# Weights handed over transposed and packed, the query fold taken in blocks: a gated cross-attention and FFN kernel on one core

**Profiler page.** How to read it: one execution, slowest core, us unless ns; L and a number is a source line. 1 busy time by engine, 2 the same in 40 slices (tenths; PEclk the granted TensorE clock), 3 DMA queues, 4 the chain that set the end, 5 groups by cost and what they waited for, 6 DMA issues and landing times.

```text
span 214.2 us, 6270 instructions
## 1 busy us (share of the span) xinstructions
PE 197.0 (92%) x2526; PEld 172.3 (80%) x2526; DVE 174.2 (81%) x408; ACT 104.6 (49%) x191; POOL 72.2 (34%) x152
## 2 busy tenths in 40 slices
PE   7599999899999999989999989999999999999850
PEld 5487978779799997878899978898888898888720
DVE  4866299999986899998698699685866698989995
ACT  2465576557546355225636655627642533724120
POOL 3830010012999829899200130010000112644262
PEclk9999999999999999999999999999999999999995
DMA  6999993419027442000000540000400400010001
GB/s 167 259 269 294 298 277 95 101 33 266 3 48 219 127 123 63 0 3 3 3 3 3 155 94 3 0 0 8 101 3 3 101 10 19 3 49 29 24 24 49
DMA packets 21716, 17.86 MB, mean 83 GB/s; under 512 B 5524, under 2 KB 19896, under 8 KB 21688
## 3 DMA queue, kind: packets, MB, share of 16 engines
q1 hardware_dynamic: 21688, 17.46, 31.4%
HBM read 12.15 MB, written 1.05 MB: 62 GB/s over the span
## 4 chain that ended last, share of the span: by engine, by line
PE 50%; DVE 37%; issue 8%; POOL 2%; ACT 2%; POOLq 0%; DVEq 0%
PE ps L1346 7%; DVE row_max L1034 6%; PE ps L1333 5%; PE ps L1314 4%; PE ps L1335 4%; DVE q_split L1028 4%; PE ps L1182 4%; PE ps L1184 4%; PE ps L1183 4%; DVE q_split L1026 3%; DVE bn L949 3%; PE ps L1426 3%; PE ps L1356 2%; PE ps L1437 2%; PE ps L1231 2%
## 5 line engine op out<-in xcount | busy, mean ns | idle before, releaser
L912 ACT ACTIVATE probs<-ps 128x512 f32<-128x512 f32 x64 | 36.3, 595 | 29.8 <-PE ps L1335 29.1
L818 POOL TENSOR_SCALAR var_eps<-mean_var 128x1 f32<-128x1 f32 (+1 forms) x29 | 7.1, 245 | 121.3 <-DVE mean_var L950 121.2
L1034 DVE TENSOR_REDUCE row_max<-ps 128x2 f32<-128x512 f32 x64 | 42.7, 682 | 1.9 <-PE ps L1314 1.5
L1346 PE MATMUL ps<-kv,probs 128*64 128x65 f32 x1024 | 34.3, 223 | 0.0
L1346 PEld LDWEIGHTS ps<-kv,probs 128*64 128x64 f32 x1024 | 31.6, 137 | 3.1 <-issue 2.2
L1333 PE MATMUL ps<-q_hi,kv_lo 128*128 128x512 f32 x64 | 27.6, 431 | 0.0
L1314 PE MATMUL ps<-kv_hi,q_split 128*128 128x256 f32 x128 | 26.2, 296 | 0.6 <-DVE q_split L1028 0.6
L1335 PE MATMUL ps<-q_split,kv_hi 128*128 128x512 f32 x64 | 25.2, 394 | 0.0
L1314 PEld LDWEIGHTS ps<-kv_hi,q_split 128*128 128x128 f32 x128 | 20.6, 189 | 3.8 <-issue 1.2
L1182 PE MATMUL ps<-xT_lo,A_hi 128*128 128x256 f32 x64 | 18.6, 291 | 0.3
L1182 PE MATMUL ps<-B_lo,ctxT_hi 128*128 128x256 f32 x64 | 18.5, 289 | 0.0
(11 more groups left out here) (151 smaller groups left out, 431.1 us busy)
## 6 DMA issues: line engine op xcount, KB each, us to landing
q_hi<-q_split SPq DMA_DIRECT2D x16, 256.0 KB, 4.5
wq<-in_L_xattn_Wq SPq DMA_DIRECT2D x4, 512.0 KB, 8.5
wo<-in_L_xattn_Wo SPq DMA_DIRECT2D x2, 1024.0 KB, 10.8
w_rest<-in_L_ffn_d_w SPq DMA_DIRECT2D x2, 1024.0 KB, 5.4
wkcq<-in_L_xattn_w_kc_q SPq DMA_DIRECT2D x8, 192.0 KB, 4.3
out_x<-fin SPq DMA_DIRECT2D x8, 128.0 KB
wqr<-in_L_xattn_W_qr SPq DMA_DIRECT2D x4, 192.0 KB, 5.4
x<-in_x SPq DMA_DIRECT2D x8, 64.0 KB, 5.6
```

The lines of the kernel that those rows point to most:

```text
L912: act.activation(probs[:, n % PROBS_BUFS, lb, :], bank(e), ACT.Exp).then_inc(free[place[e]], 1)
L1034: dve.reduce_max(row_max[:, s % 2, 2 * j:2 * j + 2], bank(e).rearrange("p (h l) -> p h l", h=2), AX.X).then_inc(free[place[e]], 1)
L1346: ins = pe.matmul(bank(e)[q:q + 64, hh * (DC + 1):(hh + 1) * (DC + 1)], probs[:, n % PROBS_BUFS, lb, hh * P + q:hh * P + q + 64], kv1[:, k ...
```

**Timings so far.**

- runs: 216.02, 217.71, 218.82 us, median 217.71
- span of the profiled execution: 214.2 us
- time of the profiled execution beside its span: not given apart; its span lies 3.5 us under the median
- TensorE busy: 197.0 us (92%)
- VectorE busy: 174.2 us (81%)
- ScalarE, GpSimd busy: 104.6 and 72.2 us
- HBM read: 12.15 MB

**Reference program.**

```
xn  = layernorm(x)
kv  = rope(ctx)                                       # 4 x 256 x 64
q_r = ((xn @ Wq.T) per head @ w_kc_q[h]) @ W_qr[h]    # K=128, DCQ=192, R=64
k_r = kv @ W_kr[h]
ctx_c = softmax(q_r @ k_r.T) @ kv
x   = x + tanh(g_xattn) * (concat_h(ctx_c @ w_kc_kv[h].T) @ Wo.T)
# gated FFN on y = layernorm(x)
thought = layernorm(y)[last row] @ agg_w + agg_b
4 times: thought += gelu(layernorm(thought) @ d1_w + d1_b) @ d2_w + d2_b
out = y + sigmoid(y @ gate_w + gate_b) * (thought @ bc_w + bc_b)
x   = x + tanh(g_ffn) * layernorm(out)
```

**Patch.** The program that prepares the inputs (`laid_out`) hands over every tensor in the layout of its SBUF tile, one contiguous run per partition and load, and `W_kr`, `w_kc_q` and `Wo` already transposed. The small vectors come as columns, the broadcast rows in two loads. The steps `wkrT`, `wkcqT`, `woT`, `foldAT` and `vecT` are gone. `foldA` multiplies 64-column blocks of `wq` (as weights) with `qk` and gives A directly. The rings lose the removed steps; `qrT` moves to the score ring. `w_rest` lies beyond the staged weights now, and its first load waits for nothing; in exchange GpSimd waits for `foldB` before it writes `d2_parts`. The wait of the second FFN weight's load for the first eight parts stands on SP ahead of the third `q_hi` load. All orders in `SLOTS` are new; among other things, the statistics of all units stand earlier on VectorE, `f_pre` and `f_norm` of all units stand behind the last `smax`, and `out` of units 4 and 5 stands behind the last `smax` on TensorE (before, both stood ahead of it).

```diff
 RINGS = {
-    "max_ring": ("wkrT", "qk", "foldAT", "smax"),
-    "score_ring": ("wkcqT", "woT", "st"),
-    "ctx_ring": ("qrT", "foldB", "pv"),
-    "misc_ring": ("kvT", "xT", "vecT", "foldA", "gq", "shiftT", "ctxT", "out", "yT", "gate", "thoughtT", "agg",
+    "max_ring": ("qk", "smax"),
+    "score_ring": ("qrT", "st"),
+    "ctx_ring": ("foldB", "pv"),
+    "misc_ring": ("kvT", "xT", "foldA", "gq", "shiftT", "ctxT", "out", "yT", "gate", "thoughtT", "agg",
...
-                if name == "load_wkcq":
-                    _, g, i = e
-                    two = slice(HG * g + 2 * i, HG * g + 2 * i + 2)
-                    sp.dma_start(wkcq[:, two, :], t["L0_xattn_w_kc_q"].rearrange("h k q -> k h q")[:, two, :]
-                                 ).then_inc(wkcq_in[2 * g + i], 16)
...
+                if name in ("load_wqr", "load_wkcqT", "load_wq"):
+                    g = e[1]
+                    hs = slice(HG * g, HG * (g + 1))
+                    if name == "load_wqr":
+                        sp.dma_start(wqr[:, hs], t["wqr"][:, hs]).then_inc(wqr_in[g], 16)
+                    if name == "load_wkcqT":
+                        sp.dma_start(wkcqT[:, hs], t["wkcqT"][:, hs]).then_inc(wkcqT_in[g], 16)
+                    if name == "load_wq":
+                        sp.dma_start(wq[:, hs, :], t["wq"][:, hs, :]).then_inc(wq_in[g], 16)
...
-                if e == ("st", 0, 0, 0):
-
-                    filled(sp, ("foldA", NG - 1))
-                    filled(sp, ("foldB", NG - 1))
-                    sp.dma_start(w_rest[:, :].rearrange("p (b n) -> p b n", b=KB),
-                                 t["L0_ffn_d1_w"].rearrange("(b p) n -> p b n", p=P)).then_inc(d1_in, 16)
+                if name == "load_w1":
+                    sp.dma_start(w_rest[:, :], t["d1_w"]).then_inc(d1_in, 16)
                     sp.dma_start(row_pick[:, :], t["row_pick"]).then_inc(row_pick_in, 16)
...
-                if e == ("w_parts", 1, 0):
+                if name == "load_w2":
                     sp.wait_ge(w_parts_made, W_CHUNKS)
-                    sp.dma_start(w_rest[:, :].rearrange("p (b n) -> p b n", b=HB),
-                                 t["L0_ffn_d2_w"].rearrange("(b p) n -> p b n", p=P)).then_inc(d2_in, 16)
+                    sp.dma_start(w_rest[:, :], t["d2_w"]).then_inc(d2_in, 16)
...
                     pool.wait_ge(d2_in if i else d1_in, 16)
+                    if i == 1 and c == 0:
+
+                        for g in range(NG):
+                            filled(pool, ("foldB", g))
...
-                if name == "foldAT":
+                if name == "foldA":
 
                     g = e[1]
                     pe.wait_ge(wq_in[g], 16)
                     taken(pe, ("qk", g))
                     for hh in range(HG):
-                        ins = pe.matmul(bank(e)[64 * (hh % 2):64 * (hh % 2) + 64, hh // 2 * D:(hh // 2 + 1) * D],
-                                        qk[:, g % 2, hh * DC:(hh + 1) * DC], wq[:, HG * g + hh, :],
-                                        start=True, stop=True)
-                    ins.then_inc(done, 1)
-                if name == "foldA":
-                    g = e[1]
-                    taken(pe, ("foldAT", g))
-                    for kb in range(KB):
-                        for i in range(2):
-                            c = kb * HG * DC + i * P
-                            ins = pe.transpose(bank(e)[:, c:c + P], AT[:, g % 2, i, kb * P:(kb + 1) * P], ident)
-                    ins.then_inc(done, 1)
...
                         for kb in range(KB):
+                            c = kb * HG * DC + hh * DC
+                            for m in (0, 64):
+                                ins = pe.matmul(bank(e)[m:m + 64, c:c + DC],
+                                                wq[:, HG * g + hh, kb * P + m:kb * P + m + 64],
+                                                qk[:, g % 2, hh * DC:(hh + 1) * DC], start=True, stop=True)
                     ins.then_inc(done, 1)
...
+def laid_out(a):
+
+    import numpy as np
+
+    def by_rows(w):
+        return w.reshape(-1, P, w.shape[1]).transpose(1, 0, 2)
...
+        "wkrT": a["L0_xattn_W_kr"].transpose(2, 0, 1).reshape(R, H * DC),
+        "wqr": a["L0_xattn_W_qr"].reshape(H, JQ, 2, R).transpose(1, 0, 2, 3),
+        "wkcqT": a["L0_xattn_w_kc_q"].reshape(H, K, JQ, 2).transpose(2, 0, 3, 1),
+        "wq": a["L0_xattn_Wq"].reshape(H, K, D).transpose(1, 0, 2),
+        "wkckv": a["L0_xattn_w_kc_kv"].transpose(1, 0, 2),
+        "woT": a["L0_xattn_Wo"].reshape(D, H, K).transpose(2, 1, 0),
```

More of the change, by code:

```diff
@@ L67 @@
[L67 to L80, removed]
@@ L128 @@
-        "load_wkckv": (19,),
-        "load_g": (92,),
-        "load_small": (194,),
-        "load_vec": (113,),
-        "load_ffn": (178,),
-        "wkrT": (20, 55),
-        "kv_rope": (1,),
-        "g_tanh": (272,),
-        "kvT": (6, 33),
-        "vecT": (83,),
-        "wkcqT": (0, 3, 4, 15, 23, 34, 36, 37),
-        "qrT": (7, 32, 44, 48),
-        "qk": (25, 27, 45, 116),
-        "foldAT": (14, 30, 121, 125),
-        "foldA": (42, 47, 60, 64),
-        "woT": (8, 51, 63, 67, 74, 82, 84, 89),
@@ L178 @@
-        "f_y": (234, 328, 363, 372, 378, 403, 406, 417),
-        "f_pre": (340, 359, 366, 375, 390, 408, 414, 419),
-        "keep": (416,),
-        "f_norm": (347, 371, 374, 384, 398, 413, 421, 422),
+        "kvT": (0, 7),
+        "qrT": (3, 5, 8, 9),
+        "foldA": (11, 14, 22, 24),
+        "foldB": (32, 35, 45, 46),
+        "x_stats": (1, 2, 12, 13, 15, 16, 21, 23),
+        "x_norm": (4, 6, 17, 18, 39, 52, 70, 71),
+        "xT": (10, 31, 69, 130),
+        "gq": (19, 20, 28, 30, 38, 44, 51, 55, 79, 81, 88, 89, 141, 148, 150, 171),
@@ L236 @@
[L236 to L247 removed]
+        "g_tanh": (30,),
@@ new lines @@
+        "kvT": (0, 3),
+        "qrT": (1, 2, 7, 8),
+        "qk": (4, 5, 11, 14),
+        "foldA": (9, 10, 15, 16),
+        "foldB": (20, 21, 24, 25),
+        "xT": (6, 19, 46, 74),
+        "gq": (12, 13, 17, 18, 22, 26, 32, 33, 47, 49, 53, 54, 81, 85, 86, 100),
+        "shiftT": (23, 36, 51, 59, 71, 92, 109, 126),
[3 rows of a table added]
+        "ctxT": (40, 43, 61, 62, 70, 72, 89, 93, 108, 110, 123, 125, 135, 143, 144, 145),
+        "yT": (63, 79, 103, 119, 132, 136, 146, 147),
+        "gate": (82, 105, 130, 131, 137, 142, 148, 149),
@@ L331 @@
-        "wkrT": (12, 23),
-        "kv_rope": (6,),
-        "g_tanh": (14,),
-        "kvT": (15, 53),
-        "vecT": (252,),
-        "wkcqT": (0, 3, 7, 27, 38, 88, 128, 185),
-        "qrT": (16, 57, 101, 189),
-        "qk": (99, 111, 124, 173),
-        "foldAT": (39, 41, 235, 303),
-        "foldA": (37, 81, 91, 122),
-        "woT": (1, 36, 60, 61, 105, 145, 187, 224),
-        "foldB": (71, 89, 123, 177),
-        "x_stats": (5, 13, 17, 54, 138, 211, 277, 397),
-        "x_norm": (19, 34, 83, 131, 144, 180, 239, 242),
@@ L1239, in _ @@
                     if g == 0:
-                        taken(pe, ("wkrT", 0))
-                        taken(pe, ("wkrT", 1))
+                        pe.wait_ge(wkrT_in, 16)
                     for hh in range(HG):
```

565 lines of the change are left out of this document (159 added, 406 removed), and 42 rows, old and new, of the table SLOTS.

**After the run.** The edit saved 3.6% of the run time.

The changed kernel takes 213.38 us, the median of 9 runs (208.31 to 215.76), beside 217.84 for the kernel before; the ratio is 0.964, with the interval 0.958 to 0.970. So it is faster, by 2 to 4%. (The ratios leave out the slower runs, most of which show a lower TensorE clock, so the first rests on two of the nine runs; the medians have them all in.)

The account below looks back on a forecast made before the run. TensorE bounds most of the kernel, saturated loads its start, VectorE the tail: last maximum 159.6 + tail 42.2 + store 2.1 = 203.9 us, 10.3 under the profiled execution; from the 217.7 median, 207.4. Range 201.5 to 212.5.

Parts of the forecast that it names:

- first maximum: End of the start: first score row maximum begins at 25.3 us, its matmul at 24.2, 6 us earlier than before.
- The loads' rate: Start: longer runs give 350 GB/s, so 6.2 MB take 17.7 us and the last wq lands near 20.5.
- Rival 1: Start: packing doesn't speed the loads, last wq lands at 26 instead of 20.5; +2.8 us, 210.2; chance 0.13.
- rival 4: Start: TensorE idles 2.5 us, its clock may fall to 1.2 GHz; +2.2 us, 209.6; chance 0.08.
- The 6.3 us of transposes: Start, TensorE: transposes and fold work removed ahead of the first score matmul save 6.3 us, moving it to 23.7.
- the second step that failed: Start, VectorE: 15.8 us of operations from 9.28 us, before the first row maximum, end at 25.1.
- 30 to 60 us: Stage behind the first maximum: TensorE loses 3.9 us, VectorE 5.6; 9.7 us ahead at its end.
- 8.5 us deferred: 60 us to the last maximum: TensorE work put behind that maximum, 8.5 us, so it ends at 159.6.
- Rival 2: 30 to 177.8 us: new orders also close TensorE's gaps and hide more, 6 us in all; 201.4; chance 0.12.
- The tail: After the last maximum: VectorE gets 19 more instructions at 0.413 us, 7.9 us more, 42.2 in all.
- The slower rival: Deferred tail not paid back; slower if the last maximum ends after 169.9, 225.6 if as late as now; chance 0.07.
- SP's wait for the parts: SP ahead of the third q_hi load: wait ends between 49 and 57 us; cost 0, at most 4 us.

Follow-up runs that it names:

- the control: The changed kernel itself, unchanged, timed again beside three further kernels: 211.58 us, 0.978 of the kernel before.
- experiment 6: Kernel before, with its transposes and orders, but all weights and x packed contiguous by partition, not transposed: 216.0 us against 216.33, ratio 0.9994.
- experiment 7: Loads alone, no kernel work: groups of four loads varying partitions and run length; only rates given, such as 401 GB/s for 128 partitions by 4 KB.
- experiment 8: Changed kernel with eight filling matmuls behind the first kvT and the second FFN weight's load one place earlier on SP: 208.75 us, 0.965.
- experiment 9: The kernel of experiment 8 with wqr and wkcqT laid over 128 partitions instead of 96: 207.89 us, 0.961.
- experiment 1: Changed kernel with eight filling matmuls on cleared data behind the first kvT on TensorE: 210.29 us, 0.969 of the kernel before.
- experiment 5: Changed kernel with the orders of the kernel before on all queues, SP's too: 218.33 us, 1.007 of the kernel before.
- 10: Changed kernel with the old orders on all queues plus filling matmuls, five at the start and eight ahead of the second qrT: 218.14 us, 1.006.
- 4: Changed kernel with the old orders on the four engines and the new order on SP alone: 223.38 us, 1.029 of the kernel before.
- 11: The kernel of experiment 9 with the statistics of units 4 to 7 later on VectorE and five filling matmuls for eight: 215.87 us, 0.987.
- experiment 3: Changed kernel with the second FFN weight's load ahead of shiftT of unit 1 on SP: 212.3 us, 0.979 of the kernel before.

**Why the prediction was right, and where it was not.**

**The sign held; the size was too low.** By its ratio of 0.964 the kernel stands at 209.9 us, 2.5 above the forecast and inside the range; its median, 213.38, lies 6.0 above the forecast and 0.9 above the range. The miss of the profiled execution adds up from the forecast's own points: first maximum 34.0 instead of 25.3, +8.7; from it to the end of the last maximum 129.6 instead of 134.3, -4.7; tail 45.6 instead of 42.2, +3.4; last store 2.2 instead of 2.1; and 2.0 us around the span instead of 3.5, -1.5, since the 3.5 set one execution's span against another's time. 8.7 - 4.7 + 3.4 + 0.1 - 1.5 = 6.0. In the control, 211.58 us, the same sum is 8.5 - 4.8 + 1.9 + 0.1 - 1.5 = 4.2. So a start that was 8.5 us too late is hidden in part by a middle that was better than forecast; that the total came within 1 to 3% is partly luck.

**The loads' rate is the first step that failed.** The forecast took 350 GB/s for all bytes up to the last `wq`, from the nearest rows in run length, and read the slow stretch of the earlier trace rows as one of short runs. Run length is a part of it: experiment 6 gives 312 and 302 GB/s instead of 287 and 268 in the kernel before, and the last `wq` lands 2.0 us earlier. The number of partitions is the other: experiment 7 shows 289 for 96 partitions beside 381 for the same bytes on 128, both in long runs, and between experiments 8 and 9 the last `wq` lands 3.0 us earlier once the partitions are 128. "What changes is the run length" was itself wrong, for the change moved `w_kc_q` and `W_kr` from 128 partitions to 96 and 64. Both rows it chose, those of `wo` and of the FFN weight, were loads over 128 partitions; the comparison changed two things at once and was put down to one. Rival 1 had the landing right ("at 26 instead of 20.5", 25.8 measured) and priced it too low, for it looked only at the last `wq`.

**TensorE's first wait was rival 4's, and larger.** The mechanism was right: with the transposes gone nothing stood in the gap, and the clock fell to 1.2 GHz. The gap was 4.18 us instead of 2.5, since `wqr` and not `kvT` was late, and the low clock lasted to 23 us. The filling brings the first maximum forward by 1.5 us in experiment 1 and by 3.8 in experiment 8 against its control; the forecast had put 2.2 on it. The two rivals were taken as exclusive, and they came together: with the wait for the loads filled the clock stays full. The 6.3 us of transposes saved in the start were real work on TensorE and were lost, because the loads, and the low clock that came of waiting for them, set the pace up to 23 us.

**VectorE was counted without idle time, the second step that failed.** The forecast let it work without a gap from 9.28 us, 15.8 us of operations, and so had the first maximum at 25.3. The work was priced rightly: 14.74 us are busy between 9.0 and 34.0 in the changed kernel. But 10.3 us of that stretch are gaps. Even in experiment 9, with full clock and the last `wq` landed at 22.3, it is busy 14.75 of the 21.56 us from 9.02 to the first maximum at 30.6; the gaps, 6.8 us, lie nearly all ahead of 20.9, and most of them, 4.6 us, are waits for ScalarE's evictions of `qrT`, which wait for TensorE. So the chain through the three engines, and not the longer of two sums, sets this point, and loads that landed in time did not bring it to 25.3. (The ninth kernel's slower `qrT` takes 2.1 us of TensorE ahead of it.)

**30 to 60 us and the middle.** The forecast counted on 2.9 + 0.1 + 0.9 us of transposes here, and 8.5 us deferred. Experiments 5 and 10 show that under the old orders the removed work moves nothing, with 145.8 and 147.1 us from the first maximum to the end of the last. With the new orders it is 129.6, of which 10 to 12 us are only moved into the tail. Rival 2's mechanism, orders that close gaps, is a part of the truth: TensorE's idle time behind 30 us is 0.93 + 0 + 0.47 + 0 = 1.4 us up to the last maximum, before 4.0. Its price was 6 us in all, and the middle came out 4.7 us better than forecast.

**The tail.** DVE had 102 instructions there, the 83 + 19 that were counted, at 0.447 each instead of 0.413. TensorE's clock was 0.72 from 161 to 167 us; in the control and in the eighth kernel, where it was full, the tail was 44.1 and 44.2 us. So about 1.4 of the 3.4 us go with the clock, and the other 2 are the count's mean price. What the deferral gave to the middle the tail took back: 10 to 12 us longer than the old orders' 33.8, as the forecast had it in kind (7.9). The slower rival's mechanism was there; its condition, a last maximum after 169.9, was not met.

**SP's wait for the parts.** Costed at nothing, 4 us if the cover goes. In the changed kernel the load went out at 58.4 us without a wait; experiments 4 and 11 show the case without cover, with waits of 10.1 and 8.8 us on SP, of which 2.4 reached TensorE in the eleventh.

**What to carry to other kernels.**

When work goes that filled the wait for loads, ask what the loads then do: here 72 transposes removed gave nothing under the old orders, and with the new ones the start became slower. Handing a weight over transposed can change how many partitions it lands on. Read a load's rate against its partitions as well as its runs, since the DMA busy share shows neither, and count what another layout costs the matmuls: here it took back most of what the loads gained. Where two engines' sums of work are close, ask what each waits for; the longer sum is only a lower bound. Before moving an instruction on one engine, follow the chain over the in-order queues behind it: DVE's statistics held GpSimd's parts, those SP's load, that a `shiftT` load, and that TensorE.

The best version measured is the ninth, 207.89 us, 0.961 of the kernel before (0.959 to 0.963); the eighth, 208.75 us and 0.965 (0.962 to 0.968), is not clearly apart from it.

**What the runs showed of the hardware that was not expected.**

- Loads from HBM on one queue, in two us of each group and, behind the stroke, over nearly all of it: 401 / 385 GB/s over 128 partitions by 4 KB, 289 / 270 over 96, 223 / 224 over 64, 262 / 287 over 128 in runs of 512 B, all at a DMA busy share of about 1.
- Plain fp32 matmuls with 64-column weights against 128 columns took 0.062 us a record with 96 partitions throughout and 0.094 with 128 and 64 by turns, at full clock. Whether the change of shape or the 64-partition ones cost it wasn't tried apart.
- The granted clock can miss a slow stretch. In experiment 5 the row of 16 to 18 us says 1.00 while the records take their double time:

```profile
15.49 1.98 PE L928 MATMUL ps<-wkcqT,wqr 96*64 96x128 f32 x16 [1.57 <-DMA wqr<-in_wqr]
```

```profile
16.00:18.00 2.00, 2.00 (x17) 1.67 (x14) 0.08 (x1) 0.47 (x2) 0.00 (x0) 1.00 1.03 229
```

  16 such records take 1.09 us in experiment 1. The durations decide, not the column.
- The low clock at the start ended near 23 us in one profile of the changed kernel; in experiment 3, whose program differs only in a load issued near 50 us, it ended at about 15.
